# A two-stage layer network on one core: the second LayerNorm of each group of four batches computed tile by tile under the last product

## The diff under test

LN2 of every group is now done as the last group did it before: `ln2_stats`, `ln2_root`, `ln2_recip` and `ln2_relu` per row tile, run in `y_step` of the same group, and ACT applies mean and deviation inside the ReLU (scale and bias), four 128x128 instructions per tile. The statistics, the scaling on DVE and the ReLU on ACT in the next group's `u_step` and `v_step` are gone. The last tile of a group crosses into the next group: its reciprocal stands behind the first low part on DVE, its four ReLUs behind the second `u` copy on ACT. In the last group the work is as it was but for one `settle` (a semaphore increment) per tile. The rest of the diff renames semaphores and drops the buffers of the old form.

```diff
@@ -983,40 +981,32 @@
                 act.activation(ut_h[b % 2][:, k, :], u_bank(b, k)[:, :], ACT.Copy).then_inc(uh_done, 1)
                 if isinstance(g, int) and (g, b, k) == (0, 1, 0):
                     norm_root(act, ln.norm, GB - 1)
-                if k == 1 and b and prev:
-                    relu(g - 1, b - 1)
+                if (b, k) == (0, 1) and prev:
+                    ln2_relu(g - 1, T - 1)
             if isinstance(g, int) and (g, b) == (0, 1):
                 keep["scalar_g"](act)
                 first_norm_act(act, ln, 0, GB - 1)
-            if prev:
-                norm_root(act, ln2n, GB * (g - 1) + b)
-
-        def relu(g, b):
-            n = GB * g + b
-            wait(act, ln2n.norm_done, n + 1)
-            act.activation(h2[:, b, :, :], h2[:, b, :, :], ACT.Relu).then_inc(h2_done, 1)
-
-        def tail_root(t):
-            wait(act, tail_var, t + 1)
+
+        def ln2_root(g, t):
+            wait(act, ln2_var, T * g + t + 1)
             act.activation(std_all[:, GB * t:GB * (t + 1)], mv_all[:, GB * t:GB * (t + 1), 1], ACT.Sqrt,
-                           bias=ln2n.eps[:, 0:1]).then_inc(tail_std, 1)
-
-        def tail_relu(t):
-            wait(act, tail_sh, t + 1)
+                           bias=ln.norm.eps[:, 0:1]).then_inc(ln2_std, 1)
+
+        def ln2_relu(g, t):
+            wait(act, ln2_sh, T * g + t + 1)
+            if t == 0:
+                wait(act, k_mm, NB * (2 * g - 1) + 2)
             for c in range(GB):
                 n = t * GB + c
                 act.activation(h2[:, c, t, :], v[:, 0, t, c, :], ACT.Relu, bias=shift_all[:, n:n + 1],
                                scale=std_all[:, n:n + 1]).then_inc(h2_done, 1)
 
         def y_step(g, t):
-            if not last_group(g):
+            if last_group(g) and t == T - 1:
                 return
-            if t == 1:
-                wait(act, k_mm, NB * PR + 2)
-            if 0 < t < T - 1:
-                tail_relu(t - 1)
-            if t < T - 1:
-                tail_root(t)
+            if t:
+                ln2_relu(g, t - 1)
+            ln2_root(g, t)
 
         def tail():
             def high(item):
...
@@ -1056,10 +1046,10 @@
                     act.activation(x_res[:, :, :].rearrange("p t d -> p (t d)"), tail_bank(i)[:, :], ACT.Copy).then_inc(vn_done, 1)
 
             high(EARLY[0])
-            tail_relu(T - 2)
-            tail_root(T - 1)
+            ln2_relu(LAST, T - 2)
+            ln2_root(LAST, T - 1)
             high(EARLY[1])
-            tail_relu(T - 1)
+            ln2_relu(LAST, T - 1)
             high(("t", 0))
             high(EARLY[3])
             high(("t", 1))
...
@@ -1086,8 +1076,6 @@
 
         def v_step(g, b, following):
             n = GB * g + b
-            if b == GB - 1 and has_prev(g):
-                relu(g - 1, b)
             if following:
                 if b:
                     first_norm_act(act, ln, g + 1, b - 1)
...
@@ -1146,38 +1131,30 @@
                 wait(dve, v_mm, T * (GB * g + b - 1))
                 dve.tensor_tensor(ut_l[b % 2][:, k, :], u_bank(b, k)[:, :],
                                   ut_h[b % 2][:, k, :].bitcast(F32), ALU.subtract).then_inc(ul_done, 1)
-                if k == 0 and b and prev:
-                    scale_h2(g - 1, b - 1)
-                if k == 1 and prev:
-                    wait(dve, x1_add, T * g)
-                    norm_stats(dve, ln2n, GB * (g - 1) + b, x1_rows(b), range(T))
-                    norm_var(dve, ln2n, GB * (g - 1) + b)
+                if (b, k) == (0, 0) and prev:
+                    ln2_recip(g - 1, T - 1)
             if isinstance(g, int) and g == 0 and b < 2:
                 for part in (2 * b, 2 * b + 1):
                     first_norm_dve(dve, ln, 0, GB - 1, part)
 
-        def scale_h2(g, b):
-            norm_recip(dve, ln2n, GB * g + b)
-
-            norm_scale(dve, ln2n, x1_rows(b), lambda t: h2[:, b, t, :], range(T))
-
-        def tail_stats(t):
-
-            wait(dve, x1_add, T * LAST + t + 1)
+        def ln2_stats(g, t):
+
+            wait(dve, x1_add, T * g + t + 1)
             for c in range(GB):
                 ins = dve.bn_stats(stat_all[:, t * GB + c, :], v[:, 0, t, c, :])
-            ins.then_inc(tail_st, 1)
-            wait(dve, tail_st, t + 1)
+            ins.then_inc(ln2_st, 1)
+            wait(dve, ln2_st, T * g + t + 1)
+            settle(dve, waits_met)
             for c in range(GB):
                 ins = dve.bn_aggr(mv_all[:, t * GB + c, :], stat_all[:, t * GB + c, :])
-            ins.then_inc(tail_var, 1)
-
-        def tail_recip(t):
-            wait(dve, tail_std, t + 1)
-            dve.reciprocal(std_all[:, GB * t:GB * (t + 1)], std_all[:, GB * t:GB * (t + 1)]).then_inc(tail_rs, 1)
-            wait(dve, tail_rs, t + 1)
+            ins.then_inc(ln2_var, 1)
+
+        def ln2_recip(g, t):
+            wait(dve, ln2_std, T * g + t + 1)
+            dve.reciprocal(std_all[:, GB * t:GB * (t + 1)], std_all[:, GB * t:GB * (t + 1)]).then_inc(ln2_rs, 1)
+            wait(dve, ln2_rs, T * g + t + 1)
             dve.scalar_tensor_tensor(out=shift_all[:, GB * t:GB * (t + 1)], in0=mv_all[:, GB * t:GB * (t + 1), 0], scalar=-1.0,
-                                     in1=std_all[:, GB * t:GB * (t + 1)], op0=ALU.mult, op1=ALU.mult).then_inc(tail_sh, 1)
+                                     in1=std_all[:, GB * t:GB * (t + 1)], op0=ALU.mult, op1=ALU.mult).then_inc(ln2_sh, 1)
 
         def tail():
             def low(item):
...
@@ -1225,15 +1202,13 @@
                     wait(dve, keep["g_done"], T)
                 if t == 0:
                     wait(dve, x1_out, 16 * GB * g)
-                    wait(dve, ln2n.norm_done, GB * (g - 1) + b + 1)
+                    wait(dve, h2_done, GB * (T * (g - 1) + T - 1) + b + 1)
                     wait(dve, zl_done, T * g)
                     wait(dve, v2l_done, GB * (g - 1) + b + 1)
                 dve.tensor_tensor(v[:, :, t, b, :], ps_v[t % 2][:, 0:3 * D].rearrange("p (j d) -> p j d", j=3),
                                   keep["g"][:, t, :].rearrange("p (j d) -> p j d", j=3), ALU.add).then_inc(v_add, 1)
                 if following:
                     first_norm_dve(dve, ln, g + 1, b, t)
-            if b == GB - 2 and has_prev(g):
-                scale_h2(g - 1, b + 1)
 
         def z_step(g, t):
             wait(dve, z_mm, T * g + t + 1)
...
@@ -1246,10 +1221,9 @@
             wait(dve, xv_done, GB * (g + 1))
             dve.tensor_tensor(v[:, 0, t, :, :], ps_z[t % 2][:, :].rearrange("p (b d) -> p b d", b=GB),
                               v[:, 0, t, :, :], ALU.add).then_inc(x1_add, 1)
-            if last_group(g):
-                if t:
-                    tail_recip(t - 1)
-                tail_stats(t)
+            if t:
+                ln2_recip(g, t - 1)
+            ln2_stats(g, t)
 
         def back(g, pair, lo, hi):
             pr = 2 * g + pair
...
@@ -1359,7 +1333,7 @@
                     wait(pe, *freed(max(j for j in range(NB) if j % NK == i), pr - 1))
                 if kind == "t":
                     b = 2 * pair + c
-                    wait(pe, h2_done, GB * g + b + 1)
+                    wait(pe, h2_done, GB * (T * g + T - 1) + b + 1)
                     for t in range(T):
                         mm = turned(pe, ps[:, t * 128:(t + 1) * 128], h2_raw[:, b, t, :], ident_r)
                 elif kind == "v":
...
@@ -1380,7 +1354,7 @@
                     wait(pe, *freed(i, PR - 1))
                 wait(pe, v_add, T * B)
             for c in range(GB):
-                wait(pe, h2_done, GB * LAST + GB * t + c + 1)
+                wait(pe, h2_done, GB * (T * LAST + t) + c + 1)
                 turned(pe, HT_BANKS[c][:, t * 128:(t + 1) * 128], h2_raw[:, c, t, :], ident_r).then_inc(tr_mm, 1)
 
         def tail():
```

More of the change, by code:

```diff
@@ L673, in ode_stage @@
     exp_out = sb("exp_out", [128, 1])
-    ln2n = Norm(sb, sem, "ln2", ln.norm.eps)
     ps_u = [bank(f"ps_u{i}") for i in range(2)]
@@ L682, in ode_stage @@
     waits_met = ln.waits_met
-    ln2n.waits_met = waits_met
     u0, u0_h, u0_l, u0_done, u0l_done = ln.u0, ln.u0_h, ln.u0_l, ln.u0_done, ln.u0l_done
@@ L694, in ode_stage @@
     v_out = sem("v_out")
-    tail_st, tail_var, tail_std, tail_rs, tail_sh = (
-        sem(n) for n in ("tail_st", "tail_var", "tail_std", "tail_rs", "tail_sh"))
+    ln2_st, ln2_var, ln2_std, ln2_rs, ln2_sh = (
+        sem(n) for n in ("ln2_st", "ln2_var", "ln2_std", "ln2_rs", "ln2_sh"))
     rv_done = sem("rv_done")
@@ L1075, in tail @@
             high(("t", 3))
-            act.activation(exp_out[:, :], ln2n.eps[:, 0:1], ACT.Exp).then_inc(exp_ready, 1)
+            act.activation(exp_out[:, :], ln.norm.eps[:, 0:1], ACT.Exp).then_inc(exp_ready, 1)
             rest_v(LATE[1])
@@ L1138, in vector @@
     def vector(dve):
-        def x1_rows(b):
-            return lambda t: v[:, 0, t, b, :]
         def u_step(g, b, prev):
@@ L1197, in tail @@
```

(2 more changed lines are left out.)

## The computation

```python
h = relu(layernorm(x))                       # LN1
x = x + ode(h, adj, ...)                     # 8 Euler steps of a linear system
h = relu(layernorm(x))                       # LN2
x = x + attention(h @ W, mask = (adj == 0))  # 4 heads of 32, softmax over 512 nodes
```

## Baseline

| what | value |
|---|---|
| time, median of 3 runs | 648.84 us (646.23 to 650.37) |
| the profiled execution's own time | 647.61 us |
| its span in the trace | 645.6 us |
| granted TensorE clock, share of full | 0.991 |
| PE busy | 614.6 us, 95% |
| DVE busy | 476.7 us, 74% |
| ACT busy | 400.3 us, 62% |
| POOL busy | 128.5 us, 20% |

### Profiler output for the unedited kernel

One profiled execution on the slowest core, in us unless ns is written; L12 is line 12 of the kernel. 1 busy time (PEld: TensorE's weight loads), 2 busy tenths in 40 slices (PEclk: granted clock), 3 DMA queues, 4 the chain that ended last, 5 costly groups with the idle time before them and its releaser, 6 DMA issues.

```text
span 645.6 us, 12992 instructions
## 1 busy us (share of the span) xinstructions
PE 614.6 (95%) x3743; PEld 476.7 (74%) x3743; DVE 476.7 (74%) x1339; ACT 400.3 (62%) x951; POOL 128.5 (20%) x122
## 2 busy tenths in 40 slices
PE   8999999999899998999999978999999999999997
PEld 6688987899778997788897756666666666666664
DVE  6766552578534777325753679999999999999996
ACT  6354321233542334412224579999999999999995
POOL 6332253024320134400223600000000011000000
PEclk9999999999999998999999998999999999999999
DMA  3010200310444001351107899888888888888831
GB/s 118 18 50 16 67 17 1 115 33 34 164 159 135 32 32 51 140 185 48 33 17 246 172 332 355 174 189 186 187 185 186 185 189 184 184 187 181 189 101 38
DMA packets 48803, 82.57 MB, mean 128 GB/s; under 512 B 5120, under 2 KB 13952, under 8 KB 48640
## 3 DMA queue, kind: packets, MB, share of 16 engines
q1 hardware_dynamic: 48336, 82.07, 47.6%
q10 hardware_dynamic: 432, 0.07, 0.1%
HBM read 52.76 MB, written 29.36 MB: 127 GB/s over the span
## 4 chain that ended last, share of the span: by engine, by line
ACT 29%; PE 22%; issue 8%; DVE 2%; ACTq 0%; DVEq 0%
ACT v L1644 19%; ACT p_t L1630 8%; PE ps_z L1323 2%; PE ps_z L1328 2%; PE ps_z L1324 2%; PE ps_u L108 2%; PE ps_v L108 2%; PE ps_u L109 2%; PE ps_u L110 2%; PE ps_v L110 2%; PE ps_v L109 1%; PE ps_t L89 1%; PE ps_s L1749 1%; PE ps_k L89 1%; ACT o_t L1640 1%
## 5 line engine op out<-in xcount | busy, mean ns | idle before, releaser
L1644 ACT ACTIVATE v<-v,low 128x512 f32<-128x512 f32 x256 | 184.5, 736 | 2.4 <-DVE low L1691 2.4
L1691 DVE CUSTOM_DVE_ANT_0 v<-ps_s,pL 128x512 f32<-128x512 f32 x256 | 167.4, 682 | 3.7 <-issue 1.5
L89 PEld LDWEIGHTS ps_t<-ident,v_raw 128*128 128x128 f32 x1024 | 112.6, 141 | 44.0 <-ACT p_t L1630 10.6
L89 PE MATMUL ps_t<-ident,v_raw 128*128 128x128 f32 x1024 | 122.1, 243 | 13.1 <-ACT p_t L1630 10.6
L1749 PE MATMUL ps_s<-pL,pH 128*128 128x512 f32 x256 | 122.6, 480 | 2.2 <-DVE low L1691 1.1
L1664 DVE COPY p_t<-ps_t 128x512 f32<-128x512 f32 x128 | 88.0, 688 | 1.5 <-PE ps_t L89 1.5
L1630 ACT ACTIVATE p_t<-ps_t 128x512 f32<-128x512 f32 x128 | 76.8, 600 | 1.4 <-PE ps_t L89 1.2
L1749 PEld LDWEIGHTS ps_s<-pL,pH 128*128 128x128 f32 x256 | 48.2, 188 | 30.8 <-DVE low L1691 17.8
L108 PE MATMUL ps_v<-rH,ut 128*128 128x384 f32 x192 | 65.9, 343 | 5.1 <-DVE v L1231 5.1
L1615 POOL TENSOR_TENSOR o_n<-o_n,x 128x512 f32<-128x512 f32 x15 | 19.3, 1289 | 253.6 <-DVE o_n L1675 253.6
L110 PE MATMUL ps_v<-rH,ut 128*128 128x384 f32 x192 | 65.1, 339 | 0.0
(11 more groups left out here) (261 smaller groups left out, 1082.9 us busy)
## 6 DMA issues: line engine op xcount, KB each, us to landing
pH<-qk_dram SPq DMA_DIRECT2D x64, 256.0 KB, 6.8
pL<-qk_dram SPq DMA_DIRECT2D x64, 256.0 KB, 7.6
qk_dram<-qk SPq DMA_DIRECT2D x12, 512.0 KB, 3.3
x_ln<-in_x SPq DMA_DIRECT2D x16, 256.0 KB, 2.9
x_res<-in_x SPq DMA_DIRECT2D x16, 256.0 KB, 2.6
x_dram<-v SPq DMA_DIRECT2D x16, 256.0 KB, 3.1
v_sb<-v_dram SPq DMA_DIRECT2D x16, 256.0 KB, 9.3
x<-x_dram SPq DMA_DIRECT2D x16, 256.0 KB, 5.3
```

What stands on the lines that cost most here:

```text
L89: return pe.transpose(out.bitcast(F32R), raw, ident[:, :])
L1644: act.activation(s_ring[:, n % RING, :], s_ring[:, n % RING, :], ACT.Exp, bias=low[:, n:n + 1], scale=-1.0, accum_out=lsum[par][:, n:n + 1 ...
L1691: dve.tensor_tensor_reduce(s_ring[:, n % RING, :], ps_s[S_BANK[n]][:, :], mask[:, n // HEADS, :], -SCALE, 3.0e38, ALU.add, ALU.min, low[:, ...
```

## Measured

Run time went down by 1.2%.

| | before | after |
|---|---|---|
| time, median of 4 runs | 648.80 us (646.23 to 650.37) | 640.65 us (640.30 to 641.39) |
| the profiled execution's own time | 647.61 us | 640.30 us |
| its span | 645.6 us | 638.5 us |
| granted TensorE clock over the span | 0.991 | 0.991 |
| PE, DVE, ACT busy | 614.6, 476.7, 400.3 us | 613.2, 456.2, 411.2 us |

The ratio of the times is 0.988, 95% interval 0.9857 to 0.9904: faster by 1.2%, about 8 us. VectorE lost 20.5 us of work and ScalarE gained 10.9 us; neither number is the gain. In three later series the kernel before had medians of 647.56, 647.48 and 647.69 us over 19, 13 and 7 runs, so the 648.80 us above lies on the high side of it and the usual gain is nearer 7 us.

A forecast was written before the change was run, and what follows sets the result against it. The prediction took TensorE to bound the groups: 648.84 us before, less 5.1 us of TensorE waits, plus 0.7 us for three group borders, gave 644.4 us, with a range of 641.8 to 648.2.

The forecast's parts named there:

- TensorE bounds the groups: In the groups TensorE hardly stops between products; work another engine gives up is worth only the waits TensorE then loses.
- the scaling between the adds: Scaling of LN2's last batch, between third- and fourth-batch adds, makes VectorE late; TensorE waits three times, 5.1 us in all.
- 5.1 us was the ceiling of the gain: TensorE's three waits before a v product cap the gain at about 5.1 us, not the 23 us of busy time.
- The start of the sum: The time of the kernel before, 648.84 us, from which the forecast subtracted the gain and to which it added costs.
- the three borders of two groups: Where one group meets the next, slack is some 0.3 us; 0 to 0.5 us charged each, 0.7 us in all.
- the added work fits under y: Per y tile, VectorE's about 2.3 us and ScalarE's 1.65 plus about 0.3 keep up with TensorE's 2.8 us or more.

## Review

### Why the gain was larger than predicted

The main cause of the measured gain: in the kernel before, four scalings on VectorE stood in one piece between the adds of the third and the fourth batch, ran against POOL (3.1 us in groups 1 and 2 and 2.1 us in group 3, where they take 1.1 us with POOL idle), and made TensorE stand 2.2, 2.2 and 0.7 us; in the profiled execution the clock also fell to 1.2 GHz behind one of the two long waits. The change takes the block away. Putting the same four scalings back into the changed kernel at that place brought the time back to 647.16 us, as slow as before; at another place they cost nothing (640.62 us); and the old kernel with the four spread between the adds, all its work kept, took 640.83 us. With the block left in the old kernel in one piece at its old place, and POOL made to wait until it was done, the block took 1.12 us and the kernel 641.72 us. So it took both, the place and POOL's work beside it. The forecast was 644.4 us with a range from 641.8 to 648.2; measured were 640.65.

- **That TensorE bounds the groups, and that the gain is to be sought in its waits,** was right. VectorE's 20.5 us less of work are not the gain: the old kernel with all of that work, spread, was faster by 6.7 us.
- **That the scaling between the adds was what made VectorE late** was right, and is shown by the runs above. That it stood in the way mostly because POOL drew it out from 1.1 to 3.1 us was not in the forecast.
- **That 5.1 us was the ceiling of the gain** is the step that failed. The prediction took the idle time of the three waits as their whole cost; the trace shows 7.1 us of it. From the last matmul ahead of a wait to the first behind it, each wait cost 0.17 us more than its idle time, 5.6 us in all. And behind a 2.2 us wait the matmuls ran at half clock for some 3 us, which cost 1.5 us once in the profiled execution. The row of granted clock in the page before had it at 0.8 in that slice (an 8 among 9s), and the forecast has no term for it. When TensorE worked through the two long waits on transposes that nobody needed, with VectorE as late as before, the time fell by 1.1 us (the interval of the ratio, 0.9974 to 0.9999, only just leaves out none) and the slowest run from 649.14 to 647.59 us. With the short third wait filled too there was no gain, 648.10 us: the transposes outlasted that wait by over 1 us, and the stage behind the groups was 1 us longer for a reason that stays open. The clock is therefore estimated at about 1 us of the difference on average, and, if it falls behind neither or both of the long waits, at none to some 3 us in a single execution.
- **The start of the sum** was high. 648.84 us was the median of three runs of a kernel whose runs spread over 3 to 4 us; in 19 later runs it was 647.56 us. Of those 19, the runs near 646.2 us had a granted clock of 0.996 to 0.997, those above 649 us one of 0.988 to 0.991. That is a hint and no proof, since the mean over the span also holds stretches behind the groups: the changed kernel had 0.990 at 640.53 us and 0.994 at 641.39. The changed kernel has no long wait in the groups, and its four runs spread over 1.1 us. A gain of 5.6 us of waits and about 1 us of clock gives some 6.7 us, and 647.56 - 640.65 is 6.9.
- **That the three borders of two groups would cost 0.7 us in all** was wrong by all of it. The low part that frees the next bank was ready 0.4 to 0.7 us before TensorE wanted the bank; the slack was forecast at 0.3 us and there was no reason to charge for it.
- **The parts of the miss**: from 644.4 to 640.65 us are 3.75 us. The start accounts for 1.3, the border for 0.7, the 0.17 us at each wait for 0.5 and the clock for about 1, which makes 3.5. All four moved the time the same way, and no single one would have put it below the range: the costs left out of the waits alone give 644.4 - 1.5 = 642.9 us. That the start was 1.3 us high was chance, three runs out of a wide spread.
- **That the added work fits under y** was right: the four ReLUs of a tile took 1.65 us on ScalarE, and VectorE still stood 0.5 us and more before each add of y, where it had stood 2.1 to 2.6 us in groups 0 to 2.

What stays open: of two waits of the same 2.2 us in one execution, one was followed by half clock and the other was not, and no run shows what decides it. That a run's time is set by none, one or two such stretches was argued from the times and clocks, not seen in a trace of each.

### What to carry to other kernels

A block on the helping engine is paid where the bounding engine waits next, not by its length alone: look for the one place where it stands in the way, and move or spread the block before rewriting the work. Price a wait of TensorE with what comes behind it, by the starts of the matmuls and the granted clock, not by its idle time alone. Where an instruction takes a multiple of what the same instruction takes elsewhere, look at what POOL does at that moment; letting POOL wait can be the cheapest cure, as one such wait added to the old kernel gave 641.72 us against 647.69 us.

### What the runs showed of the hardware

A VectorE scaling of a 128x128 float32 tile, memory to memory, took 0.34 us with POOL idle (four in a row 1.12 us, so 0.28 us each) and in the block up to 1.33 us while POOL ran a 128x512 subtraction or add. The four scalings of the block in group 2 of the kernel before (durations in ns, min/median/max):

```profile
L159 DVE TENSOR_SCALAR h<-v,ln_mv,ln_std x4: 334/833/1325, 243.5 to 246.3; 128x128 f32<-128x128 f32 x4
```

The slowest of the four is about as long as a whole POOL instruction (1.29 us), as if it stood behind one. The time of four scalings in a row goes by how many POOL instructions they meet: 1.12 us with none, 2.05 us with one, 3.08 us with two, all in the kernel before. With POOL held back the block, too, took 1.12 us. Timeline of the kernel before, a row of four that met one:

```profile
220.81 1.30 POOL L956 TENSOR_TENSOR v<-v,x_res 128x512 f32<-128x512 f32 x1
220.91 2.05 DVE L159 TENSOR_SCALAR h<-v,ln_mv,ln_std 128x128 f32<-128x128 f32 x4
```

VectorE's adds from PSUM with one operand in memory took 0.54 to 0.56 us, beside POOL or not. The Trainium skill, page "SBUF — State Buffer", section "Who interferes with whom", says that `tensor_scalar` can enter a mode that takes the ports VectorE shares with GpSimd, and that the second to come then fully blocks. The trace agrees with the blocking, with the 2.05 and 3.08 us above; in which mode the scalings ran, no trace here shows.

TensorE's clock fell from 2.4 to 1.2 GHz after it had stood for only 2.0 to 2.2 us amid otherwise unbroken work: once in two such waits of the kernel before, and in both of the kernel with the block put back, within 0.3 us of the restart behind one of them and 1.2 us after it behind the other. It stayed at full behind the wait of 0.7 us in group 3 (granted clock 1.00 from 332 to 342 us), and when transposes filled a long wait to all but 0.2 us, four times out of four. The Trainium skill, page "TensorE: Matmul & The Clock Gate", section "Wait — 56ns, not 53.3ns?", gives the spacing of matmuls at the lower clock as their columns over 1.2 GHz, from which 0.32 us is estimated for 384 columns. The trace agrees, with 0.32 us.
